# An attention and soft-experts layer: two buffers of mixed rows, sequence 0 finished in third steps, first running maximum of a unit behind the combines

### What does this kernel compute?

```python
x = L0_attn_x                                     # (2, 1024, 256)
x = _layernorm(x + attention(x), axis=-1)         # 16 heads, causal
# soft experts: B=2, N=1024, D=256, E=16, S=128, H=64
x_ln = (x - mean) / jnp.sqrt(var + LN_EPS) * gamma + beta
x_n = _l2norm(x_ln, -1) * scale
mu_n = _l2norm(mu, 0)
logits = jnp.einsum('bnd,des->bnes', x_n, mu_n)
dispatch = jax.nn.softmax(logits, axis=1)
combine = jax.nn.softmax(logits.reshape(B, N, E * S), axis=-1)
slot_in = jnp.einsum('bnd,bnes->besd', x_ln, dispatch)
h = jax.nn.gelu(jnp.einsum('besd,edh->besh', slot_in, W1) + b1, approximate=False)
slot_out = jnp.einsum('besh,ehd->besd', h, W2) + b2
out = jnp.einsum('bsd,bns->bnd', slot_out.reshape(B, E * S, D), combine)
x = _layernorm(x + out, axis=-1)
```

### Which lines change?

`mixed` gets one buffer for each sequence, and the wait of the first combines for `vary_3` goes. `finish` of sequence 0 moves from steps 18, 19, 20 and 21 (1, 2, 3 and 2 tiles) to steps 18, 22 and 26 (3, 3 and 2 tiles); `vary_3` moves to step 26, `std_3` to 28, `inv_3` to 29, and the normalisation and stores to steps 29 and 30. The statistics of sequence 1 are taken in steps 2 and 6 (4 tiles each) instead of 0, 1 and 2; `deviations` moves from step 2 to step 6, and `centre` and `length` move with it. The running maximum of a unit's first expert is issued in the unit's first step behind the combines of tiles 6 and 7 instead of at the end of the step before, and the one of its second expert goes behind these combines too.

```diff
--- before.py
+++ after.py
@@ -1058,14 +1058,14 @@
 
         if sequences == 1:
             return
-        if s == 2:
+        if s in (2, 6):
+            moments(1, range(s - 2, s + 2))
+        if s == 6:
             deviations(1)
-        for j in {6: (0,), 7: (1, 2), 10: (3,)}.get(s, ()):
+        for j in {7: (0, 1), 10: (2, 3)}.get(s, ()):
             put(("centre", 1, j), ("gamma", 1, j), ("beta", 1, j))
         for j in {10: (0, 1), 11: (2, 3)}.get(s, ()):
             put(("squares", 1, j))
-        if s == 11:
-            put(("length", 1))
         if s == 12:
             put(("inv_length", 1))
         if s == 13:
@@ -1085,8 +1085,6 @@
         changed = s == experts and sequences > 1
         last_unit = v == units - 1
         unfolded = live and u % 4 == 3
-        if s == experts + 6 and sequences > 1:
-            put(("vary_3", 0, 0))
         if changed:
             spread(v - 1, (4, 5))
         if ripe and j == 1 and not last_unit:
@@ -1105,8 +1103,10 @@
             weight_parts(v, 3)
         if ripe and j == 0 and not changed and not last_unit:
             put(("gelu", v))
-        if s == experts + 8 and sequences > 1:
-            put(("std_3", 0, 0), ("inv_3", 0, 0))
+        if s == experts + 12 and sequences > 1:
+            put(("std_3", 0, 0))
+        if s == experts - 4 and sequences > 1:
+            put(("length", 1))
         if ahead and not change:
             put(("logits", s + 1))
         if ripe and j == 1 and unfolded:
@@ -1119,8 +1119,6 @@
             slots(v, 1)
         if j == 3:
             split_mu(s + 3)
-        if s in (0, 1, 2) and sequences > 1:
-            moments(1, ((0, 1), (2, 3, 4), (5, 6, 7))[s])
         if s == experts - 2 and sequences > 1:
             turn_units(1, (0, 1))
             put(("later_unit", 1, 2), ("later_unit", 1, 3))
@@ -1173,10 +1171,14 @@
         if j == 0 and not changed:
             spread(v - 1, (4, 5))
         if ahead and not change:
-            put(("run", s + 1), ("inverse", s + 1))
+            if j in (1, 2):
+                put(("run", s + 1))
+            put(("inverse", s + 1))
         if change:
             put(("gelu", u))
             begin(s + 1)
+        if s == experts - 2 and sequences > 1:
+            turn_units(1, (2, 3))
         if j == 2:
             spread(v, (2, 3))
         if j == 0 and last_unit:
@@ -1189,8 +1191,10 @@
                 put(("output", v, 0))
                 if not unfolded:
                     put(("output", v, 1))
-        if s == experts - 2 and sequences > 1:
-            turn_units(1, (2, 3))
+        if j == 0 and live:
+            if s % experts:
+                put(("run", s))
+            put(("run", s + 1))
         if s + 4 < total:
             put((f"mu_load{s % 2}", s + 4))
         if j != 3:
@@ -1199,9 +1203,14 @@
             split_w1(u + 2)
         early(s)
         if sequences > 1:
-            finish(0, {experts + 2: (0,), experts + 3: (1, 2), experts + 4: (3, 4, 5), experts + 5: (6, 7)}.get(s, ()))
-        if s in (experts + 10, experts + 11) and sequences > 1:
-            put(*[("normal_a", 0, 4 * (s - experts - 10) + t) for t in range(4)], ("store", 0, s - experts - 10))
+            finish(0, {experts + 2: (0, 1, 2), experts + 6: (3, 4, 5), experts + 10: (6, 7)}.get(s, ()))
+            if s == experts + 10:
+                put(("vary_3", 0, 0))
+            if s == experts + 13:
+                put(("inv_3", 0, 0))
+            if s in (experts + 13, experts + 14):
+                half = s - experts - 13
+                put(*[("normal_a", 0, 4 * half + t) for t in range(4)], ("store", 0, half))
     b = sequences - 1
     for part, ts in enumerate(((4, 5), (6, 7))):
         for t in ts:
@@ -1295,7 +1304,7 @@
         w2_sb = sb("w2_sb", [P, UNIT, D])
         run = sb("run", [P, N])
         peak_wide = sb("peak_wide", [P, N])
-        mixed = sb("mixed2", [P, TILES, WIDE])
+        mixed = sb("mixed2", [P, B, TILES, WIDE])
         later = sb("later", [P, 2, 2, D])
         b1_sb = sb("b1_sb", [H, E])
         bn = sb("bn2", [P, 2, 6])
@@ -1915,20 +1924,19 @@
                 if kind == "combine":
                     v, t = which
                     dve.wait_ge(done["spread"], count("spread", v, t))
+                    b = v // PER
                     if v % PER == 0:
-                        if v:
-                            dve.wait_ge(done["vary_3"], count("vary_3", v // PER - 1, 0))
-                        nc.vector.tensor_copy(mixed[:, t, :], spread_ps[:, t % 2, 0:WIDE]).then_inc(done[kind], 1)
+                        nc.vector.tensor_copy(mixed[:, b, t, :], spread_ps[:, t % 2, 0:WIDE]).then_inc(done[kind], 1)
                     else:
                         dve.wait_ge(done["faded"], count("faded", v))
                         dve.wait_ge(done["combine"], count("combine", v - 1, t))
-                        nc.vector.scalar_tensor_tensor(mixed[:, t, :], mixed[:, t, :], fade[:, v % 2, t:t + 1], spread_ps[:, t % 2, 0:WIDE],
+                        nc.vector.scalar_tensor_tensor(mixed[:, b, t, :], mixed[:, b, t, :], fade[:, v % 2, t:t + 1], spread_ps[:, t % 2, 0:WIDE],
                                                        ALU.mult, ALU.add).then_inc(done[kind], 1)
                 if kind == "finish":
 
                     b, t = which
                     dve.wait_ge(done["combine"], count("combine", b * PER + PER - 1, t))
-                    nc.vector.scalar_tensor_tensor(flat(y_row(b, t)), flat(y_row(b, t)), mixed[:, t, D:D + 1], mixed[:, t, 0:D],
+                    nc.vector.scalar_tensor_tensor(flat(y_row(b, t)), flat(y_row(b, t)), mixed[:, b, t, D:D + 1], mixed[:, b, t, 0:D],
                                                    ALU.mult, ALU.add).then_inc(done[kind], 1)
                 if kind == "stats_3":
                     b, t = which
@@ -1938,7 +1946,7 @@
 
                     b, part = which
                     ts = tiles_of(b, part)
-                    weight = mixed[:, ts, D:D + 1].rearrange("p t a -> p (t a)")
+                    weight = mixed[:, b, ts, D:D + 1].rearrange("p t a -> p (t a)")
                     settle()
                     step(nc.vector.reciprocal(inv_2[:, b, ts], weight))
                     settle()
```

### Where does the old version spend its time?

The page is one execution under the profiler, slowest core; times in us unless marked ns, Lnnn a source line. Parts: engine busy times, 40 slices in busy tenths (PEclk is TensorE's granted clock), DMA queues, the critical chain, the costliest instruction groups (busy, mean ns, idle before and its releaser), DMA issues. The chain is left out here.

```text
span 1209.4 us, 23566 instructions
## 1 busy us (share of the span) xinstructions
PE 1141.9 (94%) x8096; PEld 1050.2 (87%) x8096; DVE 810.8 (67%) x1899; ACT 791.2 (65%) x1654; POOL 711.2 (59%) x485
## 2 busy tenths in 40 slices
PE   5899999999999999999999999999899989888997
PEld 4799999999988998899999999998779879787986
DVE  4575676566676667566677666775776675776677
ACT  2566666666676667678777666764688777455664
POOL 2677667667774765687767575621278635534541
PEclk9899999999999999999999999999999999989999
DMA  3231211112111121111121112001001010010101
GB/s 100 81 113 45 48 42 44 32 31 62 42 27 32 45 57 32 45 32 27 49 58 27 31 45 62 24 6 35 19 23 32 23 32 19 18 24 17 49 10 36
DMA packets 48789, 47.57 MB, mean 39 GB/s; under 512 B 13080, under 2 KB 43288, under 8 KB 48416
## 3 DMA queue, kind: packets, MB, share of 16 engines
q1 hardware_dynamic: 48384, 45.99, 14.7%
q10 hardware_dynamic: 288, 0.07, 0.0%
HBM read 24.03 MB, written 2.10 MB: 22 GB/s over the span
## 5 line engine op out<-in xcount | busy, mean ns | idle before, releaser
L536 PE MATMUL ring<-kT,qT 128*128 128x384 f32 (+5 forms) x1152 | 244.1, 347 | 3.2 <-ACT exps L701 2.7
L701 ACT ACTIVATE exps<-ring,neg_max 128x128 f32<-128x128 f32 (+7 forms) x256 | 189.4, 743 | 55.5 <-DVE neg_max L845 54.5
L845 DVE CUSTOM_DVE_ANT_0 ring<-ring,hidden 128x128 f32<-128x128 f32 (+7 forms) x256 | 191.6, 769 | 21.3 <-PE ring L536 20.4
L718 ACT ACTIVATE exp_parts<-turned 128x512 fp32r<-128x512 f32 x192 | 114.6, 597 | 133.3 <-PE turned L551 113.4
L536 PEld LDWEIGHTS ring<-kT,qT 128*128 128x128 f32 x1152 | 185.8, 189 | 14.4 <-issue 3.8
L572 PE MATMUL mix<-exp_parts,v_parts 128*128 128x256 f32 x1152 | 184.3, 296 | 0.4 <-DVE exp_parts L863 0.4
L551 PE MATMUL turned<-ident,exps 128*128 128x128 f32 x1152 | 178.5, 273 | 4.4 <-DVE exp_parts L863 3.7
L551 PEld LDWEIGHTS turned<-ident,exps 128*128 128x128 f32 x1152 | 141.3, 141 | 22.7 <-issue 3.6
L863 DVE TENSOR_TENSOR exp_parts<-turned,exp_parts 128x512 fp32r<-128x512 f32 x192 | 131.9, 687 | 29.3 <-ACT exp_parts L718 29.1
L572 PEld LDWEIGHTS mix<-exp_parts,v_parts 128*128 128x128 f32 x1152 | 149.3, 190 | 0.6 <-DVE exp_parts L863 0.6
L973 POOL TENSOR_TENSOR cos_part<-taken,cos_sb 128x1024 f32<-128x1024 f32 x38 | 91.3, 2402 | 94.2 <-ACT taken L669 94.2
(11 more groups left out here) (224 smaller groups left out, 2188.7 us busy)
## 6 DMA issues: line engine op xcount, KB each, us to landing
rotated<-taken SPq DMA_DIRECT2D x76, 256.0 KB, 3.6
raw_q<-in_L_attn_Wq_dram SPq DMA_DIRECT2D x32, 128.0 KB, 3.6
raw_o<-in_L_attn_Wo_dram SPq DMA_DIRECT2D x32, 128.0 KB, 3.3
ffn_mu_next<-in_L_ffn_mu_dram SPq DMA_DIRECT2D x28, 128.0 KB, 2.5
y_sb<-in_L_attn_x_dram SPq DMA_DIRECT2D x2, 1024.0 KB, 7.2
exps_and_mu<-in_L_ffn_mu_dram SPq DMA_DIRECT2D x1, 2048.0 KB, 8.7
ffn_w_sb<-in_L_ffn_W_dram SPq DMA_DIRECT2D x8, 256.0 KB
ffn_w_sb<-in_L_ffn_W_dram SPq DMA_DIRECT2D x14, 128.0 KB, 2.6
```

The lines of the kernel that those rows point to most:

```text
L536: last = nc.tensor.matmul(ring_cols(item, half * BANK, piece), qT[:, H % QUERIES, a, i * P:(i + 1) * P], kT[:, G % 2, m, half * piece:(hal ...
L701: nc.scalar.activation(dst, tile, ACT.Exp, bias=neg_max[:, H % 2, i:i + 1], scale=-1.0, accum_out=row_sum[:, H % 2, i:i + 1]).then_inc(don ...
L718: nc.scalar.activation(exp_parts[:, slot % HELD, 0, :], turned[:, n % 2, :], ACT.Copy).then_inc(done[kind], 1)
L845: nc.vector.tensor_tensor_reduce(tile, tile, later, -1.0, 3.0e38, ALU.add, ALU.min, neg_max[:, H % 2, i:i + 1]).then_inc(done[kind], 1)
```

### What were the times without the change?

| what | value |
| --- | --- |
| time, median of 3 (lowest to highest) | 1211.94 us (1209.94 to 1212.6) |
| the profiled execution: own time, span | 1211.15 us, 1209.4 us |
| TensorE matmul busy, share of the span | 1141.9 us, 94% |
| VectorE / ScalarE / GpSimd busy | 67% / 65% / 59% |
| granted TensorE clock, mean of the span | 0.984 |
| granted clock, 860 to 900 us | 0.91 |
| granted clock, 1040 to 1060 us | 0.86 |
| granted clock, 1060 to 1080, 1080 to 1120 us | 0.97, 0.91 |
| `exp` of the first and of the last expert begin | 836.9 us, 1170.2 us |
| a `finish` on VectorE (8 x 2 tiles), mean over 837 to 1180 us | 1.28 us |
| the same operation at 1062.6, 1063.7 and 1064.7 us | 0.48, 0.46, 0.45 us |
| the statistics of one tile on VectorE | 0.43 and 0.18 us |

### What did the forecast say?

TensorE was taken to bound the experts' part, losing time only where VectorE comes late. 12.6 + 5 + 2 - 2 - 2 = 15.6 us, taken as 14 us because some freed waits meet the next engine: 1198 us, range 1191 to 1206 us.

### Did it help?

The kernel needs nearly the same time, 0.36% less.

The changed kernel takes 1206.93 us (median of 7 runs, 1205.91 to 1208.33) against 1211.94 us, a ratio of 0.9964 with a 95% interval of 0.9954 to 0.9974. It is 5 us faster, where 14 us was forecast; the range of 1191 to 1206 us is missed at its upper end.

What follows compares the result with a forecast made beforehand.

Steps and rivals of the forecast that it cites:

- The three waits of 5.3, 3.6 and 3.7 us would go: TensorE's longest waits for VectorE, in steps finishing sequence 0: a combine, a weight split, another unit's first combine; 12.6 us removed.
- The clock would give back 5 us: Behind each of TensorE's three longest waits the clock fell; about 1.6 us coming back three times gives 5 us more.
- Running maxima behind the combines would gain up to 2 us: In the other units, the moved running maxima remove small waits for exponentials, 2 us at most.
- The statistics would cost 0 to 2 us: Step 3's 1.68 us wait behind the deviations reappears in step 7, with four statistics tiles and two square roots: no gain, or 2 us lost.
- Three finishes in a row would cost 0.7 us each, 2 us in all: Ahead of turned-tile copies in steps 19, 23 and 27; 1.1 us per finish undisturbed, partly covered by TensorE's 4 us of work.
- The last layer norm of sequence 0 was priced at nothing in its new place: Steps 26 to 30: the prediction's sum has no cost term for this layer norm where it lands.
- the prediction's own terms (12.6 + 5 - 2 us): Three removed TensorE waits 12.6 us, clock coming back behind them 5 us, less 2 us for three finishes in a row.
- the waits and their clock were counted as 17.6 us: The three removed TensorE waits, 12.6 us, and the clock coming back behind them, 5 us.

### Why the gain was smaller than predicted: the waits it removed went, and as much waiting came back elsewhere

The main cause: besides its good part the change has two parts that cost time. Moving the end of sequence 0 alone (two buffers, finishes in steps 18, 22 and 26, its last layer norm in steps 26 to 30) took 1199.8 us against 1212.6 us, ratio 0.9904, a gain of about 12 us; moving the running maxima alone took 1217.2 us, ratio 1.0043, a loss of 5 us; moving the row statistics alone took 1215.6 us, ratio 1.0034, a loss of 4 us. In the whole change TensorE's idle time of the experts' part stayed at 35 us (35.1 before, 34.9 after), and the 5 us that were won are TensorE's busy time, through the clock. With the end of sequence 0 moved alone the idle time fell to 27.4 us.

The step of the prediction that failed is the price of work in its new place: the running maxima were counted as a gain of 2 us and cost 3 us in the changed kernel and 5 us alone, and the last layer norm of sequence 0 was counted at nothing and cost 4.38 us of waiting and 2.0 us of clock.

Point by point:

- **The three waits of 5.3, 3.6 and 3.7 us would go.** Right. None is in the trace after. The reading of the queue was right too: slow finishes and a slow running maximum stood ahead of a combine, a finish of 2.56 us stood ahead of a split of weights, and in step 24 a running maximum of 3.06 us and the small products behind the square root, one of 2.27 us, stood ahead of the first combines.
- **The clock would give back 5 us.** The size is right: behind the three waits the spreads took 1.9, 1.5 and 1.6 us longer than at the high clock, 5.0 us in all. It failed as an addition: the clock also falls behind the new waits, 3.49 us instead of 1.97 us for the gathering of step 7, 7.00 us instead of about 4.96 us for the spread of step 30, while step 3 has no such wait any more. On balance busy time went down by 4.8 us. That this equals the forecast is luck, and it is all that is left of the sum.
- **Running maxima behind the combines would gain up to 2 us.** This step failed. They cost 5 us alone, and putting them back in the changed kernel gave 3 us. The small wait for exponentials of step 4 did fall, but only from 1.57 to 0.88 us. The prediction asked only what they stood in front of before, not what they would stand in front of after. The new place puts two in a row ahead of the slots and of the turned tile of a step with a gathering. In step 4 they take 5.04 us, because GpSimd is working: with GpSimd's shift cut to 8 columns they took 2.56 us, and the wait of 2.73 us fell to 0.24 us. In step 12 they take 2.55 us, undisturbed, but they push the inverse lengths behind them into GpSimd's split of the weights (2.39 us for an instruction on 8 elements a row), and TensorE waits 2.80 us. In sequence 1 they took 2.89 us and made no wait above 0.3 us in the changed kernel, but neither did they remove one that moving the end of sequence 0 alone had not removed.
- **The statistics would cost 0 to 2 us.** Mis-sized: 4 us alone. The wait of 1.68 us turned up again (1.51 us, with the clock behind it), as foreseen. Not foreseen was ScalarE: in step 10 a second centring joined the one centring and the two squarings that were there, and 2.2 us of waiting in step 11 followed. The square root of the lengths moved into step 12 too, where the exponentials of expert 13 then began at 967.8 us though their maximum was ready at 965.8 us; but the kernel before lost 1.3 us of these 2.0 us there as well. How the 4 us divide among these is not shown.
- **Three finishes in a row would cost 0.7 us each, 2 us in all.** Mis-sized: 1.57, 1.90 and 0.90 us, 4.4 us in all.
- **The last layer norm of sequence 0 was priced at nothing in its new place.** In step 29 it costs 4.38 us of waiting and 2.0 us of clock: one product of 8 elements a row took 2.07 us beside GpSimd, and four normalisations (2.08 us together) waited for it on ScalarE, ahead of the weights of the next spread. Moving it on in the changed kernel gave 3 us. With the layer norm moved on and one finish of each three put between the combines, where VectorE was idle for 1.3 us, the kernel with only the end of sequence 0 moved fell from 1199.8 to 1191.8 us.
- **A part of the diff was not priced at all.** In step 14 the second half of the turning of sequence 1's row tiles moved ahead of a spread. It won 2.2 us between experts 14 and 16 (17.1 us before, 14.9 us after); two waits of 0.90 and 1.07 us went. It was not run by itself.
- **The total.** For the end of sequence 0 alone, the prediction's own terms (12.6 + 5 - 2 us) give 15.6 us, and 12 us was measured. That this is close is in part luck: repairing the finishes and the layer norm gave 8 us, so they had cost about that, where 2 us were counted; and with the repairs (1191.8 us, ratio 0.9832) the gain was about 20 us, where the waits and their clock were counted as 17.6 us. The move within step 14 is 2.2 us of that gain. The terms that were read in the rows were near the truth, and the error lies in the parts that were waved through as small.

The Trainium skill, page "SBUF — State Buffer", section "Who interferes with whom", says that a VectorE instruction with two SBUF inputs contends with a GpSimd instruction that reads SBUF, because its second input comes through the read interface that the two engines share, and calls that port pair an exclusive lock. The trace agrees: the slowest of that kind (running maximum 1.23 to 3.26 us, finish 0.45 to 2.56 us, the 8-element product 0.17 to 2.07 us) lie beside GpSimd instructions of 2.4 to 2.6 us, and the one run that cut GpSimd's shift made the running maxima of step 4 fast. So a small instruction can cost almost as much as the GpSimd instruction that it meets, whatever its own size.

What stays open: the three parts do not add up exactly (12 - 5 - 4 is 3 us, and 5 us was measured). With the end of sequence 0 and the running maxima moved and the statistics left, the time was 1207.4 us, no less than with all three, though the statistics cost 4 us by themselves and 4 us on top of the end of sequence 0 (1203.8 against 1199.8 us). By the same numbers the running maxima cost 3 us with the statistics moved and 8 us without. The executions of that kernel spread from 1201.3 to 1209.0 us; the fastest had a granted clock of 0.989, those above 1207 us 0.984 to 0.987. So the clock may decide more there than the waits do. That is not shown: three executions with 0.987 took 1203.4, 1205.6 and 1207.9 us, and what decides whether the clock falls was not tried.

### What carries over to other kernels?

When work is moved in an engine's queue, price it twice: what it stood in front of, and what it will stand in front of, in the step where it lands, together with everything else that lands there. Put it into a gap that the timeline shows (one finish in the 1.3 us between the combines) and away from the first instruction that the bounding engine waits for. And make a change of several parts one part at a time, each line of the diff counted: here one part was worth 12 us and hid two that cost 4 and 5 us, and the version with the good part and small repairs took 1184.1 us instead of 1206.9 us.

### What did the runs show of the hardware that was not expected?

- VectorE instructions on 128x8 elements, 0.17 to 0.23 us long elsewhere, took 2.07 to 2.39 us while GpSimd worked, products of two tensors (2.07 and 2.30 us) and also products with one number a row (2.20, 2.27 and 2.39 us).
- The clock does not follow the length of the wait: behind 2.73 us in step 5 of the changed kernel 32 matmuls took 1.97 us, at the high clock, and behind 2.80 us in step 13 the same 32 took 2.95 us; behind 1.51 us in step 7 they took 3.49 us. The same wait ends both ways: with the statistics left in place the wait of step 13 was 2.79 us, and the 32 matmuls behind it took 1.97 us.
